# Feed-forward token shift of the local stacks: transfers of SyncE in place of matrix products and ScalarE copies

## The edit

SyncE makes the shift with three transfers inside SBUF: the upper channels one partition down for both tiles, the one row that crosses from tile 0 to tile 1, and the lower channels as they are. Row 0 of tile 0, which has no token before it, is cleared once by GpSimd. The shift matmuls, the two copies of ScalarE, the two constant matrices and their loads are gone. In SyncE's order the shift of turn i-1 stands behind the first values and the tail of turn i and ahead of its second values.

```diff
-        shifted = Count(sem("shifted"), 1)
+        edge_ready = sem("edge")
+        shifted = Count(sem("shifted"), 16 * 3)
...
+                def shift_tokens(f):
+
+                    if not has(f):
+                        return
+                    tiles = slice(f % SEQ * NT, (f % SEQ + 1) * NT)
+                    sp.wait_ge(za_done.sem, za_done.done(f, NT - 1))
+                    sp.wait_ge(fhn_ready.sem, fhn_ready.done(f - 1))
+                    sp.dma_start(fhs[1:P, :, 64:CH], z[0:P - 1, tiles, 64:CH]).then_inc(shifted.sem, 16)
+                    sp.dma_start(fhs[0:1, 1, 64:CH], z[P - 1:P, f % SEQ * NT, 64:CH]).then_inc(shifted.sem, 16)
+                    sp.dma_start(fhs[:, :, 0:64], z[:, tiles, 0:64]).then_inc(shifted.sem, 16)
+
                 sp.wait_ge(cleared, own.CLEARED)
-                for i in range(N):
-                    load_vw(i, 0)
-                    load_tail(i)
+                for i in range(N + 1):
+                    if i < N:
+                        load_vw(i, 0)
+                        load_tail(i)
+                    shift_tokens(i - 1)
+                    if i == N:
+                        break
                     load_vw(i, 1)
...
+                pool.memset(fhs[0:1, 0, 64:CH], 0.0).then_inc(edge_ready, 1)
...
                 def feed_norm(f):
                     if not has(f):
                         return
-                    dve.wait_ge(shifted.sem, shifted.done(f))
+                    dve.wait_ge(edge_ready, 1)
+                    dve.wait_ge(shifted.sem, shifted.done(f, shifted.per - 1))
...
-                def copy_shifted(f):
-                    if not has(f):
-                        return
-
-                    act.wait_ge(fhn_ready.sem, fhn_ready.done(f - 1))
-                    act.wait_ge(shift_ps.sem, shift_ps.done(f))
-                    act.activation(fhs[:, :, 0:64], z[:, f % SEQ * NT:(f % SEQ + 1) * NT, 0:64], ACT.Copy)
-                    act.activation(fhs[:, :, 64:CH], psum[B_T][:, 0:NT * 64].rearrange("p (t c) -> p t c", c=64),
-                                   ACT.Copy).then_inc(shifted.sem, 1)
...
-                def shift_tokens(f):
-                    if not has(f):
-                        return
-
-                    pe.wait_ge(*free[B_T])
-                    pe.wait_ge(za_done.sem, za_done.done(f, NT - 1))
-                    for t in range(NT):
-                        out, tile = psum[B_T][:, t * 64:(t + 1) * 64], f % SEQ * NT + t
-                        last = pe.matmul(out, shift[:], z[:, tile, 64:CH], start=True, stop=(t == 0))
-                        if t:
-                            last = pe.matmul(out, carry[:], z[:, tile - 1, 64:CH], start=False, stop=True)
-                    last.then_inc(shift_ps.sem, 1)
-                    free[B_T] = shifted.sem, shifted.done(f)
...
                     out_project(i - 1, 1)
-                    shift_tokens(i - 1)
                     chunk(i, 2, "v")
...
-                        for dst, n in ((ident, "ident"), (shift, "shift"), (carry, "carry")):
-                            sp.dma_start(dst[:], dram[n]).then_inc(loaded, 16)
+                        sp.dma_start(ident[:], dram["ident"]).then_inc(loaded, 16)
```

More of the change, by code:

```diff
@@ L243, in local_stack @@
     name, W, H, depth, wts = own.name, own.W, own.H, own.depth, own.wts
-    ident, identb, shift, carry = (consts[n] for n in ("ident", "identb", "shift", "carry"))
+    ident, identb = consts["ident"], consts["identb"]
     INNER = H * HD
@@ L358, in local_stack @@
         zf_done = Count(sem("zf"), 1)
-        shift_ps = Count(sem("shift_ps"), 1)
         fst_ready = Count(sem("fst"), 1)
@@ L910, in _ @@
                     square(i + 1, 2, "k")
-                    copy_shifted(i)
                     copy_chunk(i + 1, 2, "v")
@@ L2814, in build_program @@
         ident, identb = sb("ident_sb", [P, P]), sb("identb_sb", [P, P], BF16)
-        shift, carry = sb("shift_sb", [P, P]), sb("carry_sb", [P, P])
-        consts = {"ident": ident, "identb": identb, "shift": shift, "carry": carry}
+        consts = {"ident": ident, "identb": identb}
         psum = [whole.enter_context(nc.psum_tensor(f"bank{i}", [P, 512], F32)) for i in range(8)]
@@ L2829, in _ @@
                         sp.dma_start(x[:], dram["x"].rearrange("b (t p) c -> p (b t) c", p=P)).then_inc(loaded, 16)
-                        for dst, n in ((ident, "ident"), (shift, "shift"), (carry, "carry")):
-                            sp.dma_start(dst[:], dram[n]).then_inc(loaded, 16)
+                        sp.dma_start(ident[:], dram["ident"]).then_inc(loaded, 16)
                         load_weights(sp, ga, wts("ga"))
-                        sp.wait_ge(loaded, 64)
+                        sp.wait_ge(loaded, 32)
                     @block.vector
                     def _(dve):
-                        dve.wait_ge(loaded, 64)
+                        dve.wait_ge(loaded, 32)
                         dve.tensor_copy(identb[:], ident[:]).then_inc(rounded, 1)
@@ L2881, in host_arrays @@
 def host_arrays(inp):
-    carry = np.zeros((P, P), np.float32)
-    carry[P - 1, 0] = 1.0
-    arrays = {"ident": np.eye(P, dtype=np.float32), "shift": np.eye(P, k=1, dtype=np.float32), "carry": carry}
+    arrays = {"ident": np.eye(P, dtype=np.float32)}
     modules = {"ga": grouped_weights(inp), "lo": local_weights(inp, "L0_ffn_", L0_FFN), "ca": chunk_weights(inp),
```

## The computation

```python
def shift_token(t):
    t1, t2 = jnp.split(t, 2, axis=-1)
    t2 = jnp.pad(t2, ((0, 0), (1, 0), (0, 0)))[:, :-1]
    return jnp.concatenate([t1, t2], axis=-1)

def _layer(x, wqkv, qs, ksc, wo, lg, lb, w1, b1, w2, b2):
    h = shift_token(x)
    qkv = h @ wqkv
    ...
    x = x + o @ wo
    h = shift_token(x)
    mu = h.mean(-1, keepdims=True)
    var = h.var(-1, keepdims=True)
    h = (h - mu) / jnp.sqrt(var + 1e-05) * lg + lb
    h = h @ w1 + b1
    a, g = jnp.split(h, 2, axis=-1)
    h = a * jax.nn.gelu(g, approximate=False)
    x = x + h @ w2 + b2
    return x
```

## The kernel as it stood

| what | value |
|---|---|
| time, median of 3 runs | 1014.84 us (1013.97 to 1015.98) |
| profiled execution, its own time | 1021.63 us |
| its span on the slowest core | 1019.8 us (all cores 999.4 to 1019.8) |
| TensorE busy | 871.8 us, 85% |
| VectorE busy | 659.3 us, 65% |
| ScalarE busy | 530.4 us, 52% |
| GpSimd busy | 503.4 us, 49% |
| DMA, mean over the span | 58 GB/s, 59.30 MB |

### One profiled run, no edit

The page is one execution under the profiler, slowest core; times in us unless marked ns, Lnnn a source line. Parts: engine busy times, 40 slices in busy tenths (PEclk is TensorE's granted clock), DMA queues, the critical chain, the costliest instruction groups (busy, mean ns, idle before and its releaser), DMA issues. The chain is left out here.

```text
span 1019.8 us, 24909 instructions; the slowest of 8 cores (999.4 to 1019.8 us)
## 1 busy us (share of the span) xinstructions
PE 871.8 (85%) x7471; PEld 602.2 (59%) x7471; DVE 659.3 (65%) x1606; ACT 530.4 (52%) x1041; POOL 503.4 (49%) x499
## 2 busy tenths in 40 slices
PE   4998579999999899998899986686769889878898
PEld 3776345666666666666566665454655556656576
DVE  4776377877888778787687872664546665633333
ACT  0244266876777768777587772331324565533221
POOL 6000397787787877877678770203125632601000
PEclk9999699999999999999999999897868787878899
DMA  8100032135225325225312230610502110100000
GB/s 264 44 8 11 5 79 43 38 79 144 44 43 144 80 43 145 58 43 125 84 38 59 42 61 2 192 59 0 184 1 37 26 33 17 29 10 1 1 1 11
DMA packets 139203, 59.30 MB, mean 58 GB/s; under 512 B 122913, under 2 KB 135714, under 8 KB 137922
## 3 DMA queue, kind: packets, MB, share of 16 engines
q1 hardware_dynamic: 139074, 57.71, 23.6%
HBM read 29.90 MB, written 0.52 MB: 30 GB/s over the span
## 5 line engine op out<-in xcount | busy, mean ns | idle before, releaser
L462 POOL TENSOR_TENSOR lo_t<-lo_qc,lo_table 128x256 f32<-128x256 f32 x192 | 149.5, 804 | 60.9 <-ACT lo_qc L784 52.0
L445 POOL TENSOR_TENSOR lo_rn<-lo_ssq,lo_power 128x8 f32<-128x8 f32 x96 | 170.3, 1778 | 17.1 <-DVE lo_ssq L545 16.6
L950 PE MATMUL bank<-lo_wqkv,lo_hT 128*128 128x512 f32 x288 | 144.0, 603 | 6.2 <-ACT lo_sq L792 3.8
L558 DVE TENSOR_TENSOR lo_t<-lo_qc,lo_table 128x512 f32<-128x512 f32 x96 | 76.0, 792 | 12.4 <-ACT lo_qc L784 9.4
L118 POOL MEMSET n_power<- 128x2 f32 x8 | 0.8, 101 | 166.8 <-POOLq L1253 86.3
L967 PE MATMUL bank<-ident_sb,lo_qr 128*128 128x128 f32 x384 | 61.0, 282 | 16.7 <-DVE lo_hu L663 10.7
L579 DVE TENSOR_TENSOR lo_qr<-lo_t,lo_rn 128x512 f32<-128x512 f32 x96 | 65.2, 688 | 14.3 <-POOL lo_t L474 13.1
L967 PEld LDWEIGHTS bank<-ident_sb,lo_qr 128*128 128x128 f32 x384 | 42.0, 142 | 53.6 <-issue 53.6
L474 POOL TENSOR_TENSOR lo_t<-lo_t 128x512 f32<-128x512 f32 x48 | 61.1, 1273 | 17.3 <-DVE lo_t L558 17.0
L65 PE MATMUL bank<-ident_sb 128*128 128x128 f32 x334 | 55.0, 335 | 15.7 <-PEq L2794 9.0
L536 DVE TENSOR_REDUCE lo_ssq<-lo_sq 128x8 f32<-128x512 f32 x96 | 64.1, 678 | 4.9 <-ACT lo_sq L792 4.8
(11 more groups left out here) (345 smaller groups left out, 1970.4 us busy)
## 6 DMA issues: line engine op xcount, KB each, us to landing
lo_vw<-lo_vtok SPq DMA_DIRECT2D x180, 128.0 KB, 3.4
lo_wqkv<-in_lo_Wqkv_dram SPq DMA_DIRECT2D x6, 1536.0 KB, 9.2
rf_W<-in_rf_W_dram SPq DMA_DIRECT2D x2, 2048.0 KB, 13.2
lt_vw<-lt_vtok SPq DMA_DIRECT2D x28, 128.0 KB, 3.0
lo_wo<-in_lo_Wo_dram SPq DMA_DIRECT2D x6, 512.0 KB, 9.6
lo_w<-in_lo_W_dram SPq DMA_DIRECT2D x6, 341.0 KB, 6.5
lt_wqkv<-in_lt_Wqkv_dram SPq DMA_DIRECT2D x2, 768.0 KB, 7.8
lo_w<-in_lo_W_dram SPq DMA_DIRECT2D x6, 192.0 KB, 5.9
```

The lines of the kernel that those rows point to most:

```text
L445: pool.tensor_tensor(out=rn[:, n % 4, :], in0=ssq[:, n % 4, :], in1=power[:], op=ALU.pow)\
L462: last = pool.tensor_tensor(out=dst[:, :, o:o + 32], in0=src[:, :, s:s + 32], in1=table[:, i // SEQ % 2, u // 2, row, o:o + 32].unsqueeze( ...
L558: dve.tensor_tensor(out=fresh(t1[:, n % TB, :], HD), in0=fresh(qc[:, n % 4, :], HD), in1=table[:, i // SEQ % 2, t, row, :].unsqueeze(1).to ...
L950: pe.matmul(psum[bank][:], hT[:, i % 2, t * P:(t + 1) * P], wqkv[:, i // SEQ % 2, col:col + CW], start=True, stop=True).then_inc(qkv_ready ...
```

## On the chip

New time over old: 1.0848, so slower.

The time went from 1014.4 us (median of the runs beside it) to 1099.91 us. The ratio is 1.0848, 95% interval 1.0811 to 1.0886: 85.5 us slower, outside the range of 1021 to 1045 us.

A forecast was written before the change was run, and what follows sets the result against it. The prediction took TensorE's fixed-order issue, lengthened by whatever it waits for, to bound the local stacks. 12 us (first stack) plus 6 us (second) on 1014.84 gave 1033 us, range 1021 to 1045.

The forecast's parts named there:

- the last of three transfers: Shift into fhs after z: three transfers issued one after another, last landing at 424.2 or 424.6, statistics about 1.5 us later.
- TensorE's turn of the queries: First stack, after VectorE's scaling: starts near 426.6 instead of 425.61, 1.0 us later per turn (one sequence of one layer).
- some slack: Between VectorE's scaling (first half done near 425.0) and TensorE's turn of those queries at 425.61: about 0.6 us left.
- The sum: Both local stacks: 12 turns at 1.0 us (12 us) plus 4 turns at 1.5 us (6 us), together 18 us on 1014.84.
- The second stack: VectorE already idles 1.73 us for the shift, TensorE is filled with waiting matmuls: full 1.5 us in 4 turns, 6 us.
- what TensorE waits for next: In a turn, VectorE's statistics precede its scaling of the next queries, which TensorE then turns: 1.0 us later, first stack.
- The strongest way to the other side: Transfers land within about 1.5 us, TensorE's gain counts 0.5 us in 16 turns: 1007 us; faster by over 0.2% given 0.09.

## Review

### Why the prediction was wrong

The direction was right and the size was not: 18 us were forecast and 85.5 measured. **The main cause of the outcome is the time from the completion of z, the attention sum, to the statistics of the norm: 6.02 us by transfers where the matmuls and copies took 1.67 us, with VectorE and then TensorE standing in it.** With the same transfers made beside the old path, and VectorE and TensorE not held up by them, the kernel took 1016.95 us.

- *The term that was mis-sized: the last of three transfers was to land 2.9 us after z (3.3 if landing counts from the end of the issue), from issues of 0.36 us each and 2.1 us to landing.* The statistics, which need all three, started 6.02 us after z. The issues were too small: 0.36 us was that of a 32 KB store of another stage, while here the first and the last took 0.70 and 0.68 us and the row transfer between them 2.74 us, so that the last began 3.64 us after z instead of 0.82. The landing was right for a transfer of 128 partitions (the statistics start 2.15 to 2.4 us after its issue begins) and wrong for the one of 127 partitions, which goes first. It flowed at 15 to 18 GB/s, and in the run without the row transfer that flow lasted until 5.0 to 5.5 us after its issue had begun, with the statistics 0.4 to 0.9 us behind it.
- *Why it is the transfer of 127 partitions.* With that transfer cut into 112 and 15 partitions, the row's issue fell to 0.59 us, z to statistics to 4.54 us, and the kernel to 1075.21 us, 24.7 us less. With the row left out, the full transfer behind took 2.92 us to issue, z to statistics stayed at 6.01 us and the time at 1096.63 us. The Trainium skill, page "DMA: Bandwidth & Descriptors", section "Why a DMA increments its semaphore by 16 and not by 1", states that a transfer is split over the largest number of engines, up to 16, that divides the slowest dimension on both sides, and gives 127 partitions as a case that runs on one. By that rule 112 and 15 partitions run on 16 and 15. The runs agree with it: while the transfer of 127 partitions flowed alone, the busy share of the 16 DMA engines was 0.08, near the 0.06 of a single one, and a transfer of 128 partitions reached 0.29 over 1 us. Why the next issue on SyncE has to wait meanwhile is not shown by any run.
- *What the cut leaves.* It still has four issues in a row, 2.36 us after z until the last begins, and 2.2 us more to the statistics. An estimate for this longer chain is (4.54 - 1.67) x 16 = 46 us of the 60.3 us by which the kernel still exceeds the 1014.89 us of the one before; the rest would be the lower clock behind the 4.16 us that TensorE stands, and no run separated the two. A single transfer of 128 partitions in place of one ScalarE copy put the statistics 2.27 us after z and cost 0.33% of the time.
- *The forecast that TensorE's turn of the queries comes 1.0 us later, 1.5 less some slack.* The form was right: VectorE stood, TensorE's projections came earlier (0.56 us before z was complete, where they had started 0.83 us after it) and only lengthened its wait. The amount was 3.94 us, since the delay of the statistics was 4.35 and not 1.5 us.
- *The sum held nothing for the clock.* This was missing altogether. Behind 5.64 us idle TensorE had a granted clock of 0.50 for 5 us, where it had 1.00 in the same place before, and its scores took 1.94 instead of 1.08 us. With filler matmuls in the wait of the first stack alone, and the delay as long as before, the kernel took 1082.68 us, 17.2 us less. So 3.94 us of delay plus 1.4 to 1.7 us of clock make up most of the 6.3 us that a turn of the first stack grew on core 0; the rest was not separated.
- *The second stack at 1.5 us in each of 4 turns.* It was 5.8 us a turn (38.7 against 32.8 us). The delay of the statistics was about 4.8 us there, so it passed through in full, as forecast, but it was three times as large. The last microsecond was not separated; the granted clock behind TensorE's stand of 6.12 us was 0.64 from 884 to 889 us, where core 0 of the kernel before had 1.00 in such a place.
- *That what TensorE waits for next is VectorE's scaling of the queries, held behind the wait for the transfers.* True, but not the whole: with the statistics moved behind the scaling, the queries came at 2.81 us after z, the kernel took 1076.22 us, and TensorE stood 4.64 us at the turn of the normed rows instead. Reordering VectorE gives back 23.7 of the 85.5 us, since the chain of the feed-forward is then the next that is too long.

The strongest way to the other side, transfers landing within 1.5 us of their issue and TensorE's gain counting, did not occur: even with a single transfer the statistics started 2.15 us after its issue began, and the matmuls taken from TensorE bought nothing, as it had to wait for what they made.

### What to carry to other kernels

Before matmuls or copies of a few tenths of a microsecond are traded for transfers inside SBUF, count the whole chain: each issue stands in line on its queue (mostly 0.6 to 0.7 us here), what waits for a full transfer starts some 2.2 us after its issue begins, and an engine that waits in order passes that on. Look at the partition count of each transfer: 127 partitions, one less than a full tile, flowed at 18 GB/s and held up the queue for 2.7 us, and 112 plus 15 did not. Where TensorE comes to stand for several microseconds in each turn (4.2 and 5.6 us here), look at the granted clock behind the stand and add its price, or fill the stand.

### What the runs showed of the hardware

- A transfer inside SBUF of 127 partitions by 2 runs of 256 bytes flowed at 15 to 18 GB/s with a busy share of 0.07 to 0.08 of the 16 DMA engines; one of 128 partitions moved 66 GB/s over 1 us with a share of 0.29.
- Behind such a transfer of 127 partitions the next issue on SyncE's queue took 2.7 to 2.9 us, whether that was one row or a full tile. It did so beside a busy kernel too, without slowing it by more than 0.6%.
- On SyncE, full transfers of 64 KB inside SBUF took 0.65 to 0.68 us to issue, the 56 KB of 112 partitions about 0.6, a single row behind the cut transfers 0.59, and a 32 KB store to DRAM 0.36. The 7.5 KB of 15 partitions took 0.9 us, so the issue does not follow the size alone.
- From 0.8 us after the end of a stand of 5.64 us TensorE's granted clock was 0.50 over 5 us; from 0.6 us after one of 4.16 us it was 0.67 over 5 us, and with filler matmuls in the stand 1.00.
